# Turned routing weights copied out by ScalarE, and two row loads issued ahead of the bias loads, in a hybrid block's expert stages

**Trace summary.** How to read it: one execution, slowest core, us unless ns; L and a number is a source line. 1 busy time by engine, 2 the same in 40 slices (tenths; PEclk the granted TensorE clock), 3 DMA queues, 4 the chain that set the end, 5 groups by cost and what they waited for, 6 DMA issues and landing times.

```text
span 1083.0 us, 23866 instructions
## 1 busy us (share of the span) xinstructions
PE 1028.9 (95%) x9886; PEld 851.0 (79%) x9886; DVE 798.6 (74%) x1194; ACT 614.9 (57%) x951; POOL 696.9 (64%) x684
## 2 busy tenths in 40 slices
PE   7899999999999999999999899998888889899998
PEld 6688888888888888888887788887554578788887
DVE  5789887888878888788957676455758875686554
ACT  5897877777778778787625222224863553332221
POOL 4977786787867878678782587554266323285553
PEclk9999999999999999999999999999999999999999
DMA  3322211212112121111020553303121120253311
GB/s 111 113 69 79 69 60 50 69 51 69 60 50 69 50 70 59 50 40 51 2 70 4 187 188 103 102 20 108 47 53 23 30 72 2 82 171 108 114 54 40
DMA packets 47453, 76.29 MB, mean 70 GB/s; under 512 B 11430, under 2 KB 34322, under 8 KB 47346
## 3 DMA queue, kind: packets, MB, share of 16 engines
q1 hardware_dynamic: 47346, 74.77, 21.9%
HBM read 68.46 MB, written 2.36 MB: 65 GB/s over the span
## 4 chain that ended last, share of the span: by engine, by line
PE 64%; DVE 19%; POOL 7%; ACT 4%; issue 3%; DMA 1%; SPq 0%; DVEq 0%; POOLq 0%; ACTq 0%
PE psum L698 33%; PE psum L936 8%; DVE arena L1708 6%; PE psum L670 4%; PE psum L786 4%; PE psum L778 3%; PE psum L831 3%; DVE arena L1745 2%; PE psum L1045 2%; PE psum L1009 1%; DVE arena L1982 1%; PE psum L1079 1%; DVE arena L1764 1%; DVE arena L1772 1%; PE psum L1018 1%
## 5 line engine op out<-in xcount | busy, mean ns | idle before, releaser
L698 PE MATMUL psum<-vT,split 128*128 128x512 f32 x2136 | 536.4, 400 | 12.9 <-DVE arena L1708 5.4
L698 PEld LDWEIGHTS psum<-vT,split 128*128 128x128 f32 x2136 | 388.4, 188 | 102.9 <-DVE arena L1708 7.6
L1708 DVE SCALAR_TENSOR_TENSOR arena<-psum,arena 128x1023 f32<-128x1023 f32 (+2 forms) x208 | 265.7, 1278 | 75.5 <-ACT arena L1237 52.3
L2168 POOL TENSOR_TENSOR split<-arena,split 128x256 fp32r<-128x256 f32 x178 | 134.7, 770 | 66.2 <-ACT split L1162 66.0
L2375 POOL TENSOR_TENSOR arena<-arena,bcast 128x512 f32<-128x512 f32 x64 | 85.7, 1341 | 98.8 <-ACT arena L1409 81.8
L1237 ACT ACTIVATE arena<-psum,arena 128x512 f32<-128x512 f32 x160 | 109.3, 691 | 69.9 <-PE psum L698 69.1
L1409 ACT ACTIVATE arena<-psum,arena 128x512 f32<-128x512 f32 x72 | 49.7, 690 | 165.5 <-PE psum L698 164.5
L1860 DVE SCALAR_TENSOR_TENSOR arena<-psum,arena 128x512 f32<-128x512 f32 x72 | 53.9, 749 | 102.7 <-POOL arena L2375 101.0
L936 PEld LDWEIGHTS psum<-split_down,split_hid 128*128 128x128 f32 x864 | 112.6, 191 | 9.5 <-DVE split_hid L1873 3.7
L936 PE MATMUL psum<-split_down,split_hid 128*128 128x256 f32 x864 | 115.2, 283 | 3.0 <-DVE split_hid L1873 3.0
L2195 POOL TENSOR_TENSOR arena<-arena,v 128x1021 f32<-128x1021 f32 x32 | 76.5, 2390 | 42.4 <-DVE arena L1708 42.4
(11 more groups left out here) (228 smaller groups left out, 1519.9 us busy)
## 6 DMA issues: line engine op xcount, KB each, us to landing
bcast<-scratch_a SPq DMA_DIRECT2D x32, 512.0 KB, 3.7
bcast<-scratch_e SPq DMA_DIRECT2D x32, 512.0 KB, 4.2
arena<-in_w_a SPq DMA_DIRECT2D x16, 768.0 KB, 4.4
arena<-in_wg SPq DMA_DIRECT2D x36, 128.0 KB, 3.6
arena<-in_wu SPq DMA_DIRECT2D x36, 128.0 KB, 3.6
arena<-in_wd SPq DMA_DIRECT2D x36, 128.0 KB, 3.9
arena<-in_wout_a SPq DMA_DIRECT2D x8, 256.0 KB, 2.6
arena<-in_w_b SPq DMA_DIRECT2D x10, 128.0 KB, 5.2
```

The source lines that it names most:

```text
L698: m = pe.matmul(bank, split[:, t % SPLITS, i, q, :], vT[:, j, q, half * BANK:(half + 1) * BANK], start=(n == 0), stop=(n == 3 * KD - 1))
L1708: dve.scalar_tensor_tensor(out=tile[:, s:T], in0=bank[:, 0:T - s], scalar=cw_a[:, j, i, TAPS - 1 - s:TAPS - s], in1=tile[:, s:T], op0=ALU. ...
L2168: pool.tensor_tensor(split[:, t % SPLITS, 1], raw, split[:, t % SPLITS, 0].bitcast(F32), ALU.subtract).then_inc(sem["split"], 1)
```

**Old kernel.**

- time, median of 3 runs: 1084.23 us (1082.82 to 1089.01)
- profiled execution: own time, span: 1084.22 us, 1083.0 us
- TensorE, VectorE, GpSimd, ScalarE busy: 95%, 74%, 64%, 57% of the span
- chain that ended last, by engine: PE 64%, DVE 19%, POOL 7%, ACT 4%, issue 3%, DMA 1%
- TensorE busy in 584 to 598, 598 to 610, 610 to 680 us: 12.56 of 14, 9.30 of 12, 69.91 of 70 us
- TensorE busy in 930 to 937, 937 to 948, 948 to 1060 us: 6.08 of 7, 9.61 of 11, 112.00 of 112 us

**Task.**

```python
y = gelu(einsum('bsd,edf->bsef', x, g) + gb)            # 16 routed experts, F = 128
y = y * (einsum('bsd,edf->bsef', x, w1) + b1)
experts = einsum('bsef,efd->bsed', y, w2) + b2
aff = sigmoid(einsum('bsd,de->bse', x, wa))
topk_p, topk_i = top_k(aff, 2)
topk_p = topk_p / sum(topk_p)
combine = sum(one_hot(topk_i, E) * topk_p[..., None], axis=2)
routed = einsum('bsed,bse->bsd', experts, combine)
return x + shared(x) + routed                           # shared: 2 more experts, weight 1
```

**Modification.** The copy of the transposed weights from PSUM to `c2` moves from VectorE, where it stood behind the split of step 2's hidden values, to ScalarE, where it stands ahead of the gelu of step 4; it has a semaphore of its own, `turned`. In the DMA queue the three loads of `combT` move behind the row loads of the same step (two rows).

```diff
 ROUTER = ["inc", ..., "den", "rden", "comb"]          # "combT" dropped
@@ sync_program, experts(n)
                     if s == ROUTED_AT:
-                        on.wait_ge(sem["router"], n_router(n, "combT"))
+                        on.wait_ge(sem["turned"], n + 1)
                         load("scr_e", scratch_e[n].rearrange("e (c t) -> (e c) t", c=NC),
                              G_["c2"])
                         on.wait_ge(sem["scr_e"], 16 * (n + 1))
-                        for row in ROWS_OF_PARTS:
-                            load("comb", G_["combT"][row:row + E, :], scratch_e[n])
...
                             load_row(("e", n, rows), scratch_e[n][rows:rows + 1, :])
                             rows += 1
+                    if s == ROUTED_AT:
+                        for row in ROWS_OF_PARTS:
+                            load("comb", G_["combT"][row:row + E, :], scratch_e[n])
                     if s >= 3 and s % 2 == 1 and s // 2 + 3 < EXPERTS:
                         load_expert(s // 2 + 3)
@@ ScalarE's program, experts(n)
                     if s >= 2 and s % 2 == 0:
                         expert_weights(n, s // 2 + 1)
+                    if s == COMB_TURN:
+                        on.wait_ge(sem["exp_step"], n + 1)
+                        act.copy(G_["c2"], wide_of(COMB_TURN)[:, 0:P]).then_inc(sem["turned"], 1)
                     gelu(s)
@@ VectorE's program, experts(n)
-                def route_third():
-                    on.wait_ge(sem["exp_step"], n + 1)
-                    dve.tensor_copy(G_["c2"], wide_of(COMB_TURN)[:, 0:P]).then_inc(sem["router"], 1)
-
...
                     if s == 1:
                         route_second()
-                    if s == 2:
-                        route_third()
```

More of the change, by code:

```diff
@@ L283 @@
 ROUTER = ["inc", "recip", "max1", "eq1", "key1", "km1", "one1", "comb1", "aff2", "max2", "eq2", "key2", "km2", "one2",
-          "c2", "sum", "den", "rden", "comb", "combT"]
+          "c2", "sum", "den", "rden", "comb"]
 FIELDS = ("dt", "t1", "hi", "cumlo", "tothi", "totlo", "t0", "t2", "t3", "lo", "cumhi", "wd", "dec")
@@ L338 @@
  tap0 tap term light silu z decay decay_act expo expo_sel expd ud state square sq_sum nrm normed decay_pool nar_zero ln_bias
- bias_hi bias_lo share_hi share_lo gelu gated hid hid_hi hid_lo down down_hi down_lo ones_e router res x_out exp_step
+ turned bias_hi bias_lo share_hi share_lo gelu gated hid hid_hi hid_lo down down_hi down_lo ones_e router res x_out exp_step
  bconst cw_half fixed pad piece masked masked_p y_zero gated_hi gated_lo wo_hi wo_lo out_split heads ud_b st_half tile_y y_out squared gates rms x_b x_a x_s out_lo x_lo sq_acc sq""".split()
```

**After the run.** The edit hardly moved the run time (-0.47%).

| | before | after |
|---|---|---|
| time, median of 9 runs each | 1085.66 us | 1080.96 us (1079.29 to 1082.43) |
| ratio, 95% interval | | 0.9953 (0.9939 to 0.9968) |
| profiled execution: own time, span | 1084.22, 1083.0 us | 1080.58, 1079.3 us |
| TensorE, VectorE, GpSimd, ScalarE busy | 95%, 74%, 64%, 57% | 96%, 74%, 65%, 57% |
| chain that ended last | PE 64%, DVE 19%, POOL 7%, ACT 4%, DMA 1% | PE 66%, DVE 21%, POOL 6%, ACT 3%, DMA 0% |

The kernel became 4.7 us faster; by the interval 3.5 to 6.6 us. The nine runs of before lie higher than the three that were known at first (1084.23 us).

A forecast was written before the change was run, and what follows sets the result against it. TensorE's wait for the relay at the start of each expert stage was taken as the bound; closing 1.93 + 0.77 = 2.7 us of 1084.23 gave 1081.5 us, between 1079.0 and 1084.5.

The forecast's parts named there:

- The bound: Start of each expert stage: TensorE waits for the routing-weight relay; that pause, 1.93 and 0.77 us, is all to win.
- The two links: In the relay: ScalarE's copy lets the store leave about 1.05 us earlier; bias loads moved back save 1.24 us of issuing.
- the store, leaving earlier, ended no earlier: Case for the first store, which took 2.93 us: if it ends no earlier, 1.24 + 0.77 = 2.0 us of gain remain.
- The copy's own price: ScalarE's copy of the transposed weights out of PSUM should take about as long as VectorE's 0.28 us.
- The way to a slower end: ScalarE waits for late bias copies before its next gate; TensorE loses about 4 us per stage; near 1090 us, held unlikely.
- The sum: Both expert-stage pauses close: 1.93 + 0.77 = 2.7 us, 0.25% of 1084.23; the rest of the links' 2.3 us is slack.

**Why the prediction was right in its mechanism and short in its size.**

**The bound, right.** It was said that TensorE waits at the start of each expert stage for a relay (copy out of PSUM, store, row load, gate, hidden values). After the change no wait precedes that projection, and no DMA is left on the path there. This is the main cause of the gain: with no half clock in the way, TensorE needs 10.18 and 10.17 us from the transpose to the third projection in the two stages, against 12.26 and 11.10 us in one trace of the kernel before and 12.92 and 11.27 us in another. That is 3.0 and 3.8 us. Of the wait for the relay nothing is left in the traces of the change; the time fell by 4.7 us.

**The two links, right.** The copy was to leave about 1.05 us earlier; it starts 0.34 us after the transpose starts in place of 1.46. With the copy moved alone the first pause fell from 1.93 to 0.89 us; the size is the copy's only because a store shorter by 1.38 us, a row load longer by 1.02 us and an issue longer by 0.43 us cancelled in that trace. The issue of the three bias loads, 1.24 us, was to leave the path; with the order of the loads changed alone the second pause of 0.77 us closed. Together the links were to bring the gate about 2.3 us earlier, unless the store, leaving earlier, ended no earlier. It did end earlier: in the one trace of the change where it took 2.93 us again (the one with idle matmuls in TensorE's wait behind the transpose), the row loads were issued 3.57 us after the transpose began, against 5.99 us before, which is 2.42 us. Alone, the parts gave 2.0 and 1.4 us in the stages by the traces, and 4.5 us (ratio 0.9959) and 2.7 us (0.9975) in time; together 3.0 us by the traces and a ratio of 0.9953. They overlap, because each alone nearly closes the second pause.

**The copy's own price, right.** It was put at VectorE's 0.28 us and took 0.27 us on ScalarE. The Trainium skill's page "Perfetto Trace Analysis", section "Optimizing Scalar/DVE Operations", gives ScalarE a smaller access overhead on PSUM than VectorE (about 51 against 125 ns), by which the copy would be some 0.07 us shorter, an estimate from that page; the trace shows 0.01 us, so it does not bear that out for this copy.

**The way to a slower end, wrong as expected.** It was said that ScalarE might wait for the bias loads, which now land behind 1 MB of row traffic. ScalarE made its first copy of them at 615.84 us straight behind a gelu, without idle time (615.97 us before). What did appear, in two traces of the four with the new order, is a new pause of 0.27 us at about 634 us, through a weight load and GpSimd's residual addition of 4.58 us. These are the two traces whose store took 2.93 and 3.24 us (1.57 us in the other two); that the slow store brings it is read from the chain of waits, and was not tried.

**The sum, too small: 2.7 us against a measured 4.7 us (3.5 to 6.6).** The step that failed is "that pause is all a shorter relay can win: 1.93 us in the first stage, 0.77 us in the second". Three things were left out of that term:
- A pause costs more than its idle time. The first projection behind one took 3.06 us in the chain, one in the stream 2.80: 0.26 us for each, 0.5 us in all. With it the pauses of the first trace make 3.2 us; the two expert stages took 285.4 us in that trace and 282.4 us in the trace of the change without half clock in them, 3.0 us less.
- One trace gave the size of a pause that varies. Store and row load took 2.93 and 3.96 us in the first trace of the kernel before, 3.06 and 4.49 us in the second, and the pauses summed to 2.70 and 3.54 us. In a third trace, of the kernel before with idle matmuls in the 1.28 us wait behind the transpose, the store took 1.75 us and the pauses summed to 1.92 us. The first pause alone was 0.98 to 2.59 us; at 2.59 us it is longer than the 2.3 us forecast for the two links, so that both would close always is not shown.
- Half clock (1.2 of 2.4 GHz) can follow a pause. In the second trace of before the projection behind the pause took 4.37 in place of 3.06 us, 1.3 us more; its stages took 287.3 us, 4.9 us more than that trace of the change. In the kernel after, the same came behind the wait of 1.28 us that stands behind the transpose and that the change leaves alone, in one trace in both stages, 1.5 us each, and not at all in the other trace. Over the eight traces half clock met TensorE's work in these stages three times, each time within 1.5 us behind a wait, and never in the stretches of over 100 us that it works through without one. That the wait brings it on is likely from this and not shown by a run. The Trainium skill's page "TensorE: Matmul & The Clock Gate", section "HAM oscillation — how this bites in real kernels", tells of a kernel whose waits for a DMA let the clock fall, so that the next matmuls start slow. The traces agree in part: behind the wait of 2.59 us the matmuls began at 610.18 us at full clock, and only from about 611.5 us on at half; the wait of 1.28 us is one for VectorE and not for a DMA; and the same wait in the same kernel has half clock behind it in one execution and not in another.

Set against the trace of the change without half clock in the stages, the two plain traces of before explain 3.0 and 4.9 us; against its other trace, which has half clock in both stages, 0.7 and 2.6 us. The mean of the four is 2.8 us, below the 3.5 us at which the interval of the measured gain begins. What stays open is the average: eight traces are too few to say how long the pauses are in the mean, and how often half clock falls into the stages of either kernel. It is not simply that the change lets the clock be higher: on one chip the executions of both kernels had the same mean clock, 0.991, and the ratio was 0.9950. Four idle matmuls in the 1.28 us wait left both kernels where they were within the intervals: before with them 0.9989 (0.9972 to 1.0006) of before without, the change with them 0.9950 of before without, as the change alone.

That the time itself, 1080.96 us, came within 0.6 us of the forecast of 1081.5 us is luck: the gain was forecast 2.0 us too small, and the median it was taken from, 1084.23 us of three runs, lay 1.4 us below that of nine. The two misses nearly cancel.

**What to carry to other kernels.**

Where the engine that sets the time waits on a relay of several engines and DMAs, look for links that stand behind unrelated work in an in-order program (here a copy behind a split, row loads behind loads that nobody needs soon); moving them cost nothing here. Price a pause as its idle time, plus the restart (0.26 us here), plus what the clock may do behind it, and take its length from more than one trace. And do not read a gain of a few us off a pair of spans: compare the distance between the same two instructions in the stage that was changed.

**What the hardware showed that was not expected.**

- The part outside the two expert stages (each counted from the transpose of the routing weights, the first to VectorE's first addition of the experts' output, the second to the end) was 794.6 to 801.2 us over the eight traces, in no order by kernel: 797.6 and 795.2 us for before, 794.6 and 801.2 us for the change. That spread is larger than the effect, and part of it is where half clock falls (16 matmuls that open the decay sums of the second state-space layer took 3.50 us at half clock in one trace and 2.05 us in another): the second trace of the change is the longest but one (1083.6 us), though its two expert stages are the shortest of all (282.4 us).
- The same 64 KB store to DRAM took 1.55 to 1.58 us in the second stage and anything between 1.55 and 3.24 us in the first (2.93 and 3.06 us in the two plain traces of before, 1.57 us in both of the change, 2.93 us in the change with idle matmuls in the wait behind the transpose). What makes it so was not tried.
